# Where side work stands between the score steps of an attention kernel

**Profile.** How to read it: one execution, slowest core, us unless ns; L and a number is a source line. 1 busy time by engine, 2 the same in 40 slices (tenths; PEclk the granted TensorE clock), 3 DMA queues, 4 the chain that set the end, 5 groups by cost and what they waited for, 6 DMA issues and landing times.

```text
span 4172.1 us, 79316 instructions
## 1 busy us (share of the span) xinstructions
PE 3737.8 (90%) x24532; PEld 1929.6 (46%) x24532; DVE 2663.0 (64%) x4612; ACT 1888.4 (45%) x3423; POOL 832.0 (20%) x396
## 2 busy tenths in 40 slices
PE   3899999989989998999989999899999989899898
PEld 2444445445444444445445444444444444444444
DVE  4666666666666666666666656666666666666565
ACT  0244444444444444444444444445444444444443
POOL 3221121212211221122112211221121112211121
PEclk7799999999999999999999999999999999999999
DMA  5344443455344444543444344445534444355343
GB/s 136 86 110 124 131 119 102 120 135 126 92 133 127 109 111 122 140 108 106 127 125 122 98 132 126 110 106 133 139 102 113 129 124 116 104 137 124 97 116 103
DMA packets 201852, 492.31 MB, mean 118 GB/s; under 512 B 61028, under 2 KB 102020, under 8 KB 191588
## 3 DMA queue, kind: packets, MB, share of 16 engines
q10 hardware_dynamic: 116012, 329.75, 31.0%
q1 hardware_dynamic: 85376, 156.84, 14.0%
HBM read 202.86 MB, written 193.97 MB: 95 GB/s over the span
## 4 chain that ended last, share of the span: by engine, by line
PE 60%; DVE 8%; DMA 8%; issue 6%; ACT 5%; POOL 4%; ACTq 4%; SPq 3%; POOLq 0%; DVEq 0%
PE ps_u L1023 14%; PE ps_m L987 14%; PE ps_s L1013 11%; PE ps_m L978 9%; DVE mx L758 6%; PE ps_m L941 4%; DMA qs<-d_h 4%; ACT probs L653 3%; PE ps_m L1042 2%; DMA qm<-rel_a 2%; PE ps_m L950 2%; POOL qx L472 2%; POOL rel_b L470 2%; ACTq L553 2%; DMA rsum<-rec_b 1%
## 5 line engine op out<-in xcount | busy, mean ns | idle before, releaser
L758 DVE TENSOR_REDUCE mx<-ps_m 128x1 f32<-128x512 f32 x3136 | 2005.8, 684 | 1192.7 <-PE ps_m L987 1183.9
L653 ACT ACTIVATE probs<-ps_s 128x512 f32<-128x512 f32 x3072 | 1684.4, 599 | 1423.9 <-PE ps_s L1013 1010.0
L1013 PE MATMUL ps_s<-qs,ks 128*128 128x512 f32 x3072 | 1296.5, 457 | 175.1 <-ACT probs L653 92.3
L987 PE MATMUL ps_m<-km,qm 80*128 80x512 f32 x3136 | 1235.1, 447 | 102.6 <-ACT rel_b L535 31.7
L1013 PEld LDWEIGHTS ps_s<-qs,ks 128*128 128x128 f32 x3072 | 572.3, 193 | 815.8 <-ACT probs L653 440.7
L1023 PE MATMUL ps_u<-probs,vv 128*32 128x512 f32 x6176 | 855.9, 628 | 27.1 <-DVE att L855 26.2
L987 PEld LDWEIGHTS ps_m<-km,qm 80*128 80x128 f32 x3136 | 588.2, 196 | 623.8 <-DVE mx L758 229.5
L978 PE MATMUL ps_m<-qx,tab 128*128 128x32 bf16 x9600 | 458.5, 206 | 39.2 <-POOL qx L472 34.3
L978 PEld LDWEIGHTS ps_m<-qx,tab 128*128 128x128 bf16 x9600 | 407.3, 105 | 153.6 <-issue 92.6
L470 POOL TENSOR_TENSOR rel_b<-qk,qx 64x1024 f32<-64x1024 f32 x50 | 121.4, 2428 | 1675.8 <-DVE qx L741 1675.8
L483 POOL TENSOR_TENSOR rel_a<-rel_b,zero 128x1024 fp32r<-128x1024 f32 x100 | 189.3, 1893 | 988.8 <-ACT rel_b L535 988.8
(11 more groups left out here) (86 smaller groups left out, 1259.4 us busy)
## 6 DMA issues: line engine op xcount, KB each, us to landing
qm<-rel_a SPq DMA_DIRECT2D x398, 128.0 KB, 3.4
qs<-d_w ACTq DMA_DIRECT2D x196, 256.0 KB
qs<-d_h SPq DMA_DIRECT2D x1344, 32.0 KB
ks<-d_k ACTq DMA_DIRECT2D x98, 384.0 KB
qs<-d_q ACTq DMA_DIRECT2D x98, 384.0 KB
d_q<-qk_a ACTq DMA_DIRECT2D x98, 256.0 KB, 3.4
d_k<-qk_a ACTq DMA_DIRECT2D x98, 256.0 KB, 4.3
d_w<-rel_a ACTq DMA_DIRECT2D x49, 512.0 KB, 3.1
```

The source lines that it names most:

```text
L653: nc.scalar.activation(probs[:, unit % RING, HALF * step:HALF * step + HALF], ps_s[n % BANKS][:], ACT.Exp).then_inc(exp_done, 1)
L758: nc.vector.tensor_reduce(mx[:, j, n // 2, n % 2:n % 2 + 1], bank[no % BANKS][:], AX.X, ALU.max).then_inc(free[no % BANKS], 1)
L987: nc.tensor.matmul(dst[:], qm[0:M_ROWS, j, P * (n // 2):P * (n // 2) + P], km[0:M_ROWS, j, HALF * (n % 2):HALF * (n % 2) + HALF], start=Tr ...
L1013: nc.tensor.matmul(ps_s[n % BANKS][:], ks[p][:, j, P * c:P * c + P], qs[p][:, j, cols], start=True, stop=True).then_inc(scores_ready, 1)
```

**Old kernel.**

- median of three runs: 4171.06 us (4166.14 to 4177.03)
- profiled execution, its own time: 4173.79 us
- its span: 4172.1 us
- TensorE (PE) busy: 3737.8 us, 90%
- VectorE (DVE) busy: 2663.0 us, 64%
- ScalarE (ACT) busy: 1888.4 us, 45%
- GpSimd (POOL) busy: 832.0 us, 20%
- mean granted clock of TensorE: 0.957

**Reference program.**

```python
x = x + _L0_conv_ref(_gn(x), ...)          # then the same for L1

qkv = x @ qkv_w.T + qkv_b                  # q, k, v: (8*12, 1024, 16)
attn = einsum('bqc,bkc->bqk', q * scale, k)
rel_h = einsum('bhwc,hkc->bhwk', r_q, Rh)  # q times the tables of relative positions
rel_w = einsum('bhwc,wkc->bhwk', r_q, Rw)
attn = attn + rel_h[..., :, None] + rel_w[..., None, :]
out = softmax(attn) @ v
return out @ proj_w.T + proj_b
```

**Modification.** Norm, projections and relative scores of a round stand one to four units sooner, and so do the pieces of the next image's transposition and statistics (`xt`, `gn`) and the stack fills (`M_AT`). At most one maximum piece stands behind a step of scores, two behind a unit's third step, where it was two and three. The estimates for `qk` and `v`, by which the maxima are dealt out, rise. The work itself, and the units at which ScalarE and VectorE handle the sums and reciprocals (`SUMS_AT`, `REC_AT`), are as they were.

```diff
@@ place_pieces
-        room = 2 + (n % 3 == 2)
+        room = 1 + (n % 3 == 2)
@@ round_pieces
-    places = {**V_AT, **QK_AT, **{(11 + 2 * n, 2): ("norm", n) for n in range(2)}}
+    places = {**V_AT, **QK_AT, **{(10 + 2 * n, 2): ("norm", n) for n in range(2)}}
     if s % GPI == 0:
-        places.update({(16 + n, 1): ("proj", n) for n in range(3)})
+        places.update({(14 + n, 1): ("proj", n) for n in range(3)})
     if s % GPI == 1:
-        places.update({(2, 0): ("xt", 0), (3, 2): ("xt", 1), (5, 0): ("xt", 2), (6, 2): ("xt", 3)})
-        places.update({(9, 1): ("gn", 0), (11, 1): ("gn", 1)})
+        places.update({(2, 0): ("xt", 0), (3, 2): ("xt", 1), (4, 2): ("xt", 2), (5, 2): ("xt", 3)})
+        places.update({(7, 2): ("gn", 0), (9, 1): ("gn", 1)})
@@ constants
-M_AT = (28, 29, 30)
+M_AT = (25, 26, 29)
-PE_TIME = {..., "qk": 0.95, "q2": 0, "v": 0.95, ...}
+PE_TIME = {..., "qk": 1.75, "q2": 0, "v": 1.9, ...}
-REL_AT = (20, 22, 24, 26)
-QK_AT = {(14, 0): ("qk", 0), (15, 0): ("qk", 1), (16, 2): ("q2", 0)}
+REL_AT = (17, 18, 21, 22)
+QK_AT = {(12, 0): ("qk", 0), (13, 0): ("qk", 1), (14, 2): ("q2", 0)}
```

More of the change, by code:

```diff
@@ L142 @@
 PE_STEP, PE_VALUES = 0.24, 1.25
-PE_TIME = {"max": 0.24, "turn": 0.12, "rel": 1.0, "relq": 1.0, "qk": 0.95, "q2": 0, "v": 0.95, "vt": 0.8, "norm": 0.25, "proj": 1.9, "xt": 0.6, "gn": 0.4}
+PE_TIME = {"max": 0.24, "turn": 0.12, "rel": 1.0, "relq": 1.0, "qk": 1.75, "q2": 0, "v": 1.9, "vt": 0.8, "norm": 0.25, "proj": 1.9, "xt": 0.6, "gn": 0.4}
 DVE_TIME = {"max": 0.7, "turn": 0.28, ("qk", 1): 1.4, "q2": 1.9, "vt": 0.85, "norm": 0.7, "proj": 0.7, "xt": 1.4, ("gn", 0): 0.8, ("gn", 1): 1.2}
```

**Predicted.** TensorE, busy some nine tenths of the span in one fixed order, was taken to set the loop's pace, with every wait of its own lost: 4171 + 77 + 42 - 48 - 30 = 4212 us, range 4110 to 4275 us.

**After the run.** Run time went up by 1.8%.

The changed kernel takes 4252.38 us, median of four runs (4244.03 to 4257.4); the kernel before took 4174.05 us beside it. The ratio is 1.018, 95% interval 1.0143 to 1.0216: slower by 78 us. The profiled execution took 4252.51 us, its span is 4250.8 us, and the mean granted clock of TensorE is 0.942, where it was 0.957.

The account below looks back on a forecast made before the run.

Parts of the forecast that it names:

- The norm one unit (one place of the 32 in a round) nearer to the DMA that it waits for: First norm matmul, behind unit 10's values: cover before the reciprocals' DMA goes, 1.6 us more per round, 77 us over 48.
- The relative matmuls four units behind the projection, not five: Relative matmuls waiting for GpSimd's qx: less work between costs about 1.3 us in 32 rounds, 42 us.
- The fills of the maximum stacks spread over sooner units: Round's end: spreading twelve issues over units 25, 26, 29 returns two thirds of 73 us of waits, 48 us.
- Fewer maximum pieces behind one step and ScalarE catching up: Fewer maximum pieces in a row, and ScalarE catching up while TensorE stands, give perhaps 30 us.
- Matmul work is unchanged: TensorE in the loop: the change leaves matmul work as it was, so the sum has no term for it.
- The strongest way to the other side: Round's end returns all 73 us, longer waits mostly replace later ScalarE and VectorE ones: 4098 us; faster by over 0.3%: 0.31.

**Why the prediction was right in its direction and low in its size.**

Forecast were 4212 us (4110 to 4275) and slower; measured were 4252 us, slower by 78 us. The main cause of those 78 us is TensorE's clock. The changed kernel's waits are no longer than before in sum (305 us each). But two of them grew, the first norm's for the reciprocals and the relative matmuls' for `qx`, and behind 70 of the 79 times that TensorE stands there the granted clock falls to its lower level, half of the full one. Time at half clock in the loop went from 242 to 355 us, worth 56 us of work. With TensorE kept busy through these two waits by useless matmuls, the changed kernel took 4180 us instead of 4252.

The forecast added up waits alone. By that account the change would have come out even, since the waits measured sum to the same. That it came out slower, as forecast, is due to a cost that the forecast had no term for; in this the direction was luck.

- **The norm one unit (one place of the 32 in a round) nearer to the DMA that it waits for, forecast at 77 us.** The wait grew from 15 to 89 us over the loop, 74 us: right. In time it was 93 us, shown by putting that norm back alone (4160 us), since half clock followed it.
- **The relative matmuls four units behind the projection, not five, forecast at 42 us.** Their wait for `qx` grew from 24 to 78 us, 54 us: right in its way. But a unit more of distance made the kernel 135 us faster (4118 us): it ended the whole wait, not only the added part, and 143 us at half clock with it. This term was mis-sized most.
- **The fills of the maximum stacks spread over sooner units, forecast to give 48 us of waits for these stacks and for the scores' row loads queued behind them.** Putting their old units back alone cost 49 us (4301 us), but not by the forecast's path. The waits for the stacks and for the scores' rows fell from 29 and 46 us to under 1 together; with the old units only the first came back (22.8 us), the second hardly (3.8 us), while the time at half clock grew by 82 us.
- **Fewer maximum pieces behind one step and ScalarE catching up, forecast to give 30 us.** Putting the old bound on pieces back alone cost 68 us (4321 us), by 178 us more at half clock. TensorE's waits for ScalarE fell from 122 to 38 us in the change (exponentials and relative copies), and with the old bound they were 54 us, so most of that fall isn't the bound's. A wait for VectorE's last maxima that wasn't foreseen grew by 24 us.
- **"Matmul work is unchanged": the step that failed.** It is true of the instructions (24532 matmuls in both) and not of their time: TensorE's busy time rose from 3738 to 3806 us. A sum of waits alone has no place for that.

The strongest way to the other side that was named, 4098 us, needed two things. The waits for stacks and row loads at the end of a round were to go altogether, 73 us, which they did. And the two longer waits were to replace later ones, so that only 30 us of them stayed. That came true in part: the two grew by 128 us, while the waits for ScalarE fell by 84.

The parts undone one at a time come to 93 + 135 - 49 - 68 = 111 us; the measured sum is 78. What the difference is made of is not shown: the parts may act on each other, and some were not tried alone, the sooner projections and transpositions and the other estimates for dealing out the maxima. With norm and relative work each one unit later, the rest of the change takes 4011 us, 3.9% less than the kernel before.

The Trainium skill, page "TensorE: Matmul & The Clock Gate", section "Terms", reckons the penalty of throttled time as that time multiplied by one minus the granted ratio. The runs here agree roughly, when only time in the loop is counted: waits and half of the time at half clock together give 91 us of 93 for the norm, 143 of 135 for the relative work, 59 of 68 for the bound, 67 of 49 for the fills, 273 of 241 for norm and relative work together, and 56 of 78 for the change itself.

**What to carry to other kernels.**

Price a wait of TensorE at its length and at what the clock does behind it: sum the waits and, beside them, the time at half clock in the stretch where TensorE works, before and after. Mean clock and span of the whole execution give a first figure, which here also held 119 to 135 us of its start and end. When work is moved sooner in a fixed order, look for the one consumer that now stands directly behind its producer's latency; one unit of distance decided here between 4252 and 4118 us. If such a wait can't be covered by useful work, useless work in it may pay: two constant matmuls before each of them gave 72 us here.

**What the runs showed of the hardware.**

A wait of 2.2 us for `qx` was followed by a drop of the granted clock from 1.00 (2.4 GHz) to 0.50 (1.2 GHz); TensorE had worked for 0.70 of the 2.50 us around it. All 32 such waits of the changed kernel, 1 us long or more, were followed by a drop. With useless matmuls in the wait the clock stayed at 1.00 at that place in the round shown, and fell at 5 of the 32.

A wait of 1.5 us for the reciprocals was followed by the same drop, but there TensorE had also stood 1.45 us for ScalarE 3 us earlier. Of the 47 such waits, all of 1 us or more, 38 were followed by a drop; in 14 rounds no other wait of over 0.5 us lay in the 5 us ahead, and in 9 of these the clock fell as well. With the bound on maximum pieces put back, only 3 of 42 such waits were, so the wait alone doesn't decide.

Two projections of four matmuls each that the chain shows took 3.05 us at the half clock and 1.80 us at the full one.

With that bound put back the clock also fell with hardly a wait, behind relative matmuls and bursts of maxima (TensorE had worked 3.68 of 4.30 us); that is open.
